# One small VectorE step placed after a tap instead of before it

## What was changed

In VectorE's list the call total_step(g + 1), made at t = 1, moves from before the tap RIGHT_UP to behind it. gained_step stays before that tap, and nothing else differs.

```diff
                 tap(k, LEFT_UP, 0, top_b(k)).then_inc(tap0_done, 1)
                 if k == 0:
                     sum_ahead(AHEAD - 1)
-                if t == 1 and ahead:
-                    total_step(g + 1)
                 if t == 2 and ahead:
                     gained_step(g + 1)
                 tap(k, RIGHT_UP, 0, top_b(k)).then_inc(tap2_done, 1)
+                if t == 1 and ahead:
+                    total_step(g + 1)
                 if t == 2 and ahead:
                     coef_steps(g + 1)
```

## What the kernel has to compute

```python
def _L0_conv_ref(x, ...):
    ...                                  # filt (96, 7, 7): made once, from image 0
    xp = x.reshape(n, c, DCT, h // DCT, DCT, w // DCT).mean(axis=(3, 5))
    y = jnp.sum(xp * filt[None], axis=(2, 3))
    y = y @ w1d[:, :, 1].T + b1d
    y = (y - bn1_m) * (bn1_g / jnp.sqrt(bn1_v + EPS)) + bn1_b
    y = jax.nn.relu(y)
    return x * y[:, :, None, None] + x

def _L1_conv_ref(x, ...):
    pooled = x.mean(axis=(2, 3))
    t = pooled @ w1.T
    t = gamma * (t - running_mean) * jax.lax.rsqrt(running_var + EPS) + beta
    t = jax.nn.relu(t)
    wt = (t @ w2.T + b2).reshape(b * DIM, 1, K, K) * jnp.tile(MASK, (b, 1, 1, 1))
    # MASK keeps four taps: upper left, up, upper right, left
    out = depthwise_conv(x, wt) + bias
    ...
```

## The kernel as it stood

| | |
|---|---|
| time, median of 3 runs | 220.25 us (220.08 to 220.57) |
| the profiled execution's own time | 220.57 us |
| its span | 218.5 us |
| TensorE busy | 196.0 us (90%) |
| VectorE busy | 193.4 us (89%) |
| ScalarE busy | 134.8 us (62%) |
| GpSimd busy | 172.6 us (79%) |
| chain that ended last | TensorE 47%, VectorE 34%, ScalarE 7% |

### One profiled run, no edit

How to read it: one execution, slowest core, us unless ns; L and a number is a source line. 1 busy time by engine, 2 the same in 40 slices (tenths; PEclk the granted TensorE clock), 3 DMA queues, 4 the chain that set the end, 5 groups by cost and what they waited for, 6 DMA issues and landing times.

```text
span 218.5 us, 2505 instructions
## 1 busy us (share of the span) xinstructions
PE 196.0 (90%) x742; PEld 120.5 (55%) x742; DVE 193.4 (89%) x223; ACT 134.8 (62%) x208; POOL 172.6 (79%) x169
## 2 busy tenths in 40 slices
PE   7382875999999999999999999999999999899990
PEld 3041464675666566657655764675556656665550
DVE  6137958999999999999999999999999997989992
ACT  2001115367585768576867687577658796989960
POOL 4005149799999999999999999999999996696870
PEclk9888555899999999999999999999999999999999
DMA  4999999939999999999999999999999475446677
GB/s 104 262 429 402 441 427 432 417 111 344 425 413 395 413 418 420 427 423 423 430 425 423 439 425 425 430 434 417 432 432 386 188 298 220 184 184 294 294 293 296
DMA packets 8157, 79.07 MB, mean 362 GB/s; under 512 B 1040, under 2 KB 1072, under 8 KB 2128
## 3 DMA queue, kind: packets, MB, share of 16 engines
q1 hardware_dynamic: 8144, 78.92, 88.3%
HBM read 40.38 MB, written 38.54 MB: 361 GB/s over the span
## 4 chain that ended last, share of the span: by engine, by line
PE 47%; DVE 34%; ACT 7%; issue 5%; DMA 3%; SPq 1%; DVEq 1%; ACTq 0%
PE banks L857 33%; DVE banks L643 17%; DVE xout L643 7%; ACT banks L722 4%; DVE xout L652 3%; DMA xout<-x 3%; PE banks L805 3%; PE banks L842 2%; PE banks L828 2%; PE banks L849 2%; PE banks L830 2%; PE banks L792 1%; DVE stats L533 1%; DVE sums L552 1%; DVE stats L520 1%
## 5 line engine op out<-in xcount | busy, mean ns | idle before, releaser
L857 PE MATMUL banks<-xin,diag 128*128 128x330 f32 (+4 forms) x480 | 158.7, 483 | 2.8 <-ACT banks L722 2.7
L857 PEld LDWEIGHTS banks<-xin,diag 128*128 128x128 f32 x480 | 89.2, 193 | 54.8 <-issue 36.3
L722 ACT ACTIVATE banks<-xin,wide_sb,coef 128x616 f32<-128x616 f32 (+4 forms) x77 | 84.8, 1119 | 17.0 <-DVE xout L652 10.2
L402 POOL TENSOR_TENSOR halves<-xin 128x1568 f32<-128x1568 f32 (+2 forms) x22 | 74.0, 3368 | 22.9 <-DVE count L592 13.6
L643 DVE SCALAR_TENSOR_TENSOR banks<-xin,coef,banks 128x1485 f32<-128x1485 f32 (+2 forms) x48 | 82.9, 1727 | 1.6 <-ACT banks L722 0.4
L643 DVE SCALAR_TENSOR_TENSOR xout<-xin,coef,banks 128x1485 f32<-128x1485 f32 (+4 forms) x31 | 42.1, 1377 | 0.9 <-issue 0.3
L407 POOL TENSOR_TENSOR halves<-halves 128x784 f32<-128x784 f32 x18 | 33.3, 1849 | 1.4
L652 DVE SCALAR_TENSOR_TENSOR xout<-xin,coef,banks 128x990 f32<-128x990 f32 (+1 forms) x24 | 29.1, 1212 | 1.7 <-PE banks L857 1.6
L717 ACT ACTIVATE diag<-wide_sb,coef 128x128 f32<-128x128 f32 x72 | 23.4, 389 | 10.5 <-DVE coef L579 10.5
L761 ACT ACTIVATE xout<-banks 128x616 f32<-128x616 f32 (+2 forms) x24 | 15.8, 656 | 15.4 <-PE banks L857 14.8
L412 POOL TENSOR_TENSOR rows<-halves 128x392 f32<-128x392 f32 x18 | 18.3, 1017 | 1.4
(11 more groups left out here) (79 smaller groups left out, 115.1 us busy)
## 6 DMA issues: line engine op xcount, KB each, us to landing
xin<-x SPq DMA_DIRECT2D x23, 1568.0 KB, 10.4
out<-xout SPq DMA_DIRECT2D x23, 1568.0 KB, 12.6
xout<-x SPq DMA_DIRECT2D x4, 294.0 KB, 5.2
xin<-x SPq DMA_DIRECT2D x1, 1120.0 KB, 14.7
out<-xout SPq DMA_DIRECT2D x1, 700.0 KB, 3.3
wide_sb<-wide SPq DMA_DIRECT2D x1, 499.5 KB, 16.0
xin<-x SPq DMA_DIRECT2D x1, 448.0 KB, 15.3
out<-xout SPq DMA_DIRECT2D x1, 448.0 KB, 3.4
```

What stands on the lines that cost most here:

```text
L402: eng.tensor_tensor(halves[:, j % 2, 0:end, :], cells[:, :, 0, :], cells[:, :, 1, :], ALU.add).then_inc(once_folded, 1)
L722: return sca.activation(acc, above_rows(k, first, end), ACT.Identity, bias=bias[:, k % PER:k % PER + 1], scale=weight(k, UP))
L857: return mm(to, diag[:, k % 2, which, :], grid(k)[:, irows, cols], start=False, stop=(which == LEFT), skip_group_check=True)
```

## Measured

The kernel now needs 1.1% more time.

The changed kernel took 223.28 us (median of 4 runs, 222.08 to 224.47) against 220.21 us before. The ratio is 1.0113, with a 95% interval of 1.0067 to 1.0160: slower by about 2.5 us. The four runs of the changed kernel lie in two pairs, 222.08 and 222.24 us, and 224.32 and 224.47 us, and the median falls between the pairs.

The account below looks back on a forecast made before the run. It took the middle groups as bound by a chain from VectorE's per-image sums to and along TensorE; 5 x 0.42 = 2.1 us, plus 0.05 and 0.2, made +2.35: 220.25 + 2.35 = 222.6 us, range 221.6 to 223.3.

Parts of the forecast that it names:

- The second tap starts where it did, and VectorE loses nothing of its own: VectorE, middle groups: the second tap still waits only for the first; total comes behind it, ready at 96.04 plus 0.04 hand-over.
- The product starts some 0.42 us late, five times: 2.1 us: TensorE's small gate product (L836), five middle groups: starts near 96.08 instead of 95.66, slack of 1.4 us overdrawn by 0.42.
- TensorE's list and ScalarE's late seeds both carry it on: Behind L836: TensorE's later products, and ScalarE's next diagonals and seeds with VectorE's next first tap, all move by about 0.42 us.
- The first step: First L836 product with the moved total: TensorE is behind, tap ends 50.60, product starts 50.72, so about 0.05 us lost.
- The last group: Last such group: tap fills VectorE's 1.04 us idle before total, product some 0.4 us later, ScalarE's seeds bound next tile: +0.2 us.
- The way to a faster kernel: Rival: work queued behind TensorE's wait makes it up, only 1.04 us removed idle counts: about 219.6 us; faster by over 0.2%, 4%.
- The ends together: The first such step and the last group, outside the five middle groups: about 0.05 us and +0.2 us.

## Review

### Why the prediction was right

The prediction was 222.6 us, slower, with a range of 221.6 to 223.3; measured were 223.28 us by the median, and 1.0113 times the kernel before, which makes 222.7 us on its 220.21. The main cause is the one it named. The step that writes total came 1.8 us later, and TensorE's small product, which reads it, had about 1.4 us of slack. As TensorE takes its products in order, all of its later work moved back by the overdraft, the part of the delay that the slack did not cover. That was 0.43 us in each of five groups (22.93 us for a group instead of 22.50), 2.14 us of the loss of about 2.5. With total just as late, but TensorE's product and ScalarE's step that reads its result moved down their lists so that neither stood waiting, the period was 22.50 us again and the kernel took 0.995 times the time of before.

- *The second tap starts where it did, and VectorE loses nothing of its own.* Right. The two taps ran on without a break (3.57 us), and VectorE was first idle one tile later, 0.45 us, for ScalarE's seed.
- *The product starts some 0.42 us late, five times: 2.1 us.* Right. It waited 0.36 us each time, and the five groups took 2.14 us more. The slack was real as well: with total only half a tap later the product waited for nothing (0.36 us left), and the period grew by 0.11 us for the extra instruction alone.
- *TensorE's list and ScalarE's late seeds both carry it on.* Right as to TensorE: with ScalarE freed and TensorE still waiting, the period stayed at 22.93 us, so in the changed kernel TensorE's list carries the whole loss alone and ScalarE's way adds nothing. That ScalarE's way can carry a loss is shown only for a larger delay: with TensorE freed and ScalarE waiting for a product put back by 0.83 us, the period was 23.27 us. Whether it would have carried the 0.43 us by itself was not measured.
- *The first step costs about 0.05 us.* It cost nothing that can be seen: its product has no wait.
- *The last group costs 0.2 us, as the tap fills the hole of 1.04 us but ScalarE's seeds bound the next tile.* The mechanism was right and the size a little too large. The product came 0.39 us later. VectorE's 1.04 us of idle time went, and 0.30 and 0.79 us came in its place one tile later, the second for a seed, so the next tile's first tap came 7.19 us after this tile's where it had been 7.17. The ends together were set at 0.25 us and measured 0.04.
- *The way to a faster kernel (the wait is made up by work behind it, and only the idle time removed at the end counts).* Neither half came. TensorE was busy without a break from 99 to 108 us, behind a late product, and had nothing to make the wait up with, and the idle time came back as just said. Its price of 219.6 us was off too: 220.25 - 1.04 is 219.2.
- What the sum left out is the head. The profiled execution of the changed kernel was 2.02 us longer before the moved step mattered at all. There the granted clock was 0.68 from 12 to 18 us, where it had been 0.91. The kernel before shows the same spread in other runs (spans of 217.0 to 220.6 us), and the changed kernel with only a step of ScalarE moved as well reached the same product at 50.89 us, so nothing ties the longer head to the change. It widens the interval of the measured ratio.
- That the median itself lies inside the range is in part luck. Two runs with the longer head took 224.32 and 224.47 us, outside of it, two with the shorter one 222.08 and 222.24 us, and the median between them is 0.02 us under the upper end. The periods of a group, which do not depend on the head, are what bears the mechanism out.

### What to carry to other kernels

A small step that feeds another engine is priced by the slack of the instruction that reads it, not by its own length: read when the value is ready and when its reader could start, and only the overdraft is lost, once for each time round. When a reader's engine works in order, follow that engine's list from there to the next hand-over. If it is busy throughout, the whole overdraft reaches the end, and a second engine that waits for the same reader can be a second way on: here TensorE's product alone moved out of the way made the kernel slower (23.27 us a group), and the time came back only when ScalarE was freed too. Idle time that a move removes is no gain by itself; follow the engine on to its next wait, as here 1.04 us removed came back as 0.30 and 0.79 us. The reader's place can be moved as well as the writer's.

### What the runs showed of the hardware

A wait of 0.36 us a group left TensorE's granted clock at 1.00 (2.4 GHz). One of 2.17 us, between products at full clock, was followed by a granted clock of 0.50 (1.2 GHz), and the work behind it took 3.26 us more in three of five groups, more than the wait itself, and about 1.6 us more in the other two. The Trainium skill, page "TensorE: Matmul & The Clock Gate", section "HAM oscillation — how this bites in real kernels", describes how the clock is throttled again when TensorE waits between its products. By direction the trace agrees: four products took 3.09 us behind the wait where they took 1.86 in the kernel before. The waits in the page's example are about 3 to 5 us; here 2.17 us was enough, and the measurement decides.

A VectorE step of 96 x 4 elements took 0.15 us with one input in PSUM, and 0.42 to 1.36 us with both inputs in SBUF beside a running GpSimd instruction, ending within 0.02 us of that instruction's end. The Trainium skill, page "SBUF — State Buffer", section "SBUF: two separate sides", says that VectorE and GpSimd share a pair of ports that one of them holds for a whole instruction, and that a VectorE instruction with two SBUF inputs contends for it with a GpSimd instruction that reads SBUF. The trace agrees: two of the seven such steps ended at 99.43 and 76.64 us, and the fold beside them at 99.42 and 76.62, while the step with one input in PSUM took its 0.15 us beside a running fold. So a tiny step added as a probe has to have its operands in the same memories as the one that it stands for.
